# Checks between indirect transfers in a four-layer graph network: at most about ten in flight

## The chip, the cores and the metric

One core of a Trainium2 chip runs the whole program. The metric is the device time of one execution in microseconds (us). The engines are named as the profile names them: PE (TensorE), DVE (VectorE), ACT (ScalarE), POOL (GpSimd) and SP (SyncE, which here only issues DMAs).

## What is computed

Four graph layers run one after the other over the same graph of 12,500 nodes with 64 features and 412,500 edges, which come sorted by their destination. Ahead of each layer the node features are normalised and clipped at zero, and each layer's result is added to them.

```python
h = jnp.maximum(_layernorm(x), 0.0)                    # ahead of each layer
# 1, weighted sum
x = x + jax.ops.segment_sum(h[src] * e, dst, N) @ W.T + b
# 2, pooled edge attributes, by source
seg_sum, seg_max, cnt = ...(edge_attr, src)
x = x + relu(concat([seg_sum, seg_max, seg_sum / max(cnt, 1), u]) @ W1 + b1) @ W2 + b2
# 3, relational
msg = einsum("nd,rdf->rnf", h, weight_r)[etype, src] / deg[dst]
x = x + where(deg > 0, relu(0.2 * h + 0.8 * segment_sum(msg, dst, N)), h)
# 4, attention
e = leaky_relu((z @ attn_l)[src] + (z @ attn_r)[dst])
a = exp(e - segment_max(e, dst)[dst]);  a = a / segment_sum(a, dst)[dst]
x = x + elu(segment_sum(z[src] * a, dst, N))
```

## The kernel before

**Tiling.** The edges are padded and laid out as 128 partitions by J = 3240 columns, and a chunk is L = 60 columns, so there are NCH = 54 chunks of 7,680 edges. The nodes stand in HT = 98 tiles of 128. Rows of a table in DRAM are fetched by indirect transfers that POOL issues: one instruction moves 128 rows, one to each partition, at the addresses in a column of indices. A chunk takes 60 of them.

**Stages, in order.** (1) The features are normalised and stored as `h_table`. (2) The first weighted layer, `gathered_layer("wsum", ...)`, handles chunks 0 to 17: POOL gathers the rows of `h_table` into one of two buffers (`lead_rows`), DVE multiplies by the weights and makes running sums along the edges, ACT turns the result (`wsum_S`) and its queue stores it to `scan_wsum`. Beside that, DVE makes one-hot matrices of the edges' sources and PE counts with them (`wsum_C`), which gives each source its place in a sorted order; the semaphore `oh_used` tells which one-hot buffers PE has read. (3) The sort, `scatter_by_source`, puts the edge attributes into the order of their sources. For each chunk SP loads keys, low bytes and features (lines 773, 774 and 777) once DVE has ranked the chunk before (`ranked`), DVE ranks the edges, PE and ACT look up where each source's run begins, and DVE makes `place_i`; ACT fills `row` (lines 897 to 900); POOL then issues 60 scatters into `by_src` (line 787). (4) The second weighted layer handles chunks 18 to 53 with the pooled layer beside it, which reads `by_src` back (`pool_row`, lines 385 and 386) and makes sums and maxima by source. (5) `first_layers` fetches the ends of the runs (`fetch`, line 957), applies the dense parts of layers 1 and 2 and makes the relational table. (6) The relational layer, its fetch and update, with a scatter of 98 small transfers into `er_start` (line 1403). (7) The attention layer, its fetch and update.

**Order on POOL.** POOL takes its instructions in program order. In `gather` (lines 395 to 406) a chunk waits for its indices (`index_ready`), for its buffer (`turned`) and, in the weighted layers, for `oh_used` (lines 399 and 400), and then issues its 60 gathers (line 403) without a further wait; all 60 raise one semaphore of the buffer, `gathered[s]`. In `issue` (lines 781 to 792) a chunk of the sort waits for `rows_ready` and `place_ready` and issues its scatters. After the scatter with j = 15 it waits until the previous chunk's scatters have landed, and raises `rows_used` (line 792), on which ACT waits before it fills the next chunk's rows (line 898, in `fill_rows`). `fill_rows` is a part of ACT's per-chunk sequence, which also copies the counts between PE's steps; so the chunk's places, and with them DVE's next ranking, come behind it. `fetch` issues 98 gathers, one for each node tile, in seven pieces of TP = 14 with one semaphore each, on which `await_group` and `await_fetch` wait. `gather_lead` issues the first gathers of the two weighted layers' buffers ahead of their stage.

Of the kernel before, what the change touches and what calls it, by code (L numbers as in the profile page):

```python
# [43 lines left out]
def build(nc, x, src, dst, etype, weight, attr, W0, b0, u, W1, b1, W2, b2, Wr, attn_l, attn_r, out, L):  # L44
# [11 lines left out]
    WAYS = 4  # L56
    assert NCH % 6 == 0 and HT % TG == 0 and L % WAYS == 0 and NP > N and NP < 2 ** 15 and WAYS * HT <= 512

# [17 lines left out]
    with ctx:  # L76
# [81 lines left out]
        def group_root(act, g, s_var, s_root):  # L158
# [5 lines left out]

        H = sb("H", [P, HT, D])
        early = ExitStack()
        wt_all = sb("wt_all", [P, J], c=early)
        lead = dict(rows=[sb(f"lead_rows{s}", [P, L, D], c=early) for s in range(2)],
                    gathered=[semaphore(f"lead_gathered{s}") for s in range(2)])

        def gather_lead(pool, s, chunk):

            for j in range(chunk * L, (chunk + 1) * L):
                pool.indirect_dma_start(out=lead["rows"][s][:, j - chunk * L, :], out_offset=None, in_=h_table,
                                        in_offset=bass.IndirectOffsetOnAxis(ap=src_all[:, j:j + 1], axis=0)
                                        ).then_inc(lead["gathered"][s], 16)

# [99 lines left out]
        def gathered_layer(kind, table, width, rows_out, c0, c1, index, counts=None, pooled=False, weights=None,  # L277
# [10 lines left out]
            with ExitStack() as c:  # L288
# [15 lines left out]
                index_ready, index_loaded = sem("index_ready"), sem("index_loaded")  # L304
                gathered = lead["gathered"] if pooled else [semaphore(f"{NAME}_gathered{s}") for s in range(2)]
                stored = [sem(f"stored{s}") for s in range(2)]
# [81 lines left out]
                @block.gpsimd  # L388
                def _(pool):
                    if kind == "att":  # L390
                        pool.wait_ge(key_copied, 1)
                        pool.indirect_dma_start(out=er_first[:], out_offset=None, in_=er_table,
                                                in_offset=bass.IndirectOffsetOnAxis(ap=key_first[:, 0:1], axis=0)
                                                ).then_inc(er_fetched, 16)

                    def gather(i, s):
                        pool.wait_ge(index_ready, 2 * i + s + 1)
                        pool.wait_ge(turned, 2 * i + s + 1)
                        if counts:
                            pool.wait_ge(oh_used, 2 * HG * i + (s * HG + 1 - (HG if pooled else 0)))  # L400
                        pool.sem_inc(issuing, 1)
                        for j in range(L):
                            pool.indirect_dma_start(  # L403
                                out=G[s][:, j, :], out_offset=None, in_=table,
                                in_offset=bass.IndirectOffsetOnAxis(ap=idx[s][:, j:j + 1], axis=0)
                            ).then_inc(gathered[s], 16)

                    with pool.Fori(1 if pooled else 0, NC // 2) as i:
                        for s in range(2):
                            gather(i, s)  # L410
                    if counts and not pooled:
                        pool.wait_ge(turned, NC + 1)
                        gather_lead(pool, 0, c1)
                    if pooled:
                        pool.wait_ge(pstored, 16 + 32 * NC)
                        pool.wait_ge(pstate_ready, NC + 1)
                        fetch(pool, scan_pool, end_src, H, 1, range(EARLY))

                @block.vector
                def _(dve):  # L420
# [92 lines left out]
                    def own(i, s):  # L513
# [8 lines left out]
                            else:  # L522
# [94 lines left out]
                def _(act):  # L617
# [32 lines left out]
                    def own(i, s):  # L650

                            k = 2 * i + s
                            if kind == "att":
                                act.wait_ge(ex_ready, 2 * i + s + 1)
                                nc.scalar.activation(ex[s][:], ex[s][:], ACT.Exp).then_inc(exped, 1)
                            if kind == "rel":
                                act.wait_ge(gathered[s], 16 * L * (i + 1))
# [59 lines left out]
        def scatter_by_source(lead_chunk):  # L717
# [7 lines left out]
            with ExitStack() as c:  # L725
# [28 lines left out]
                loaded = [sem(f"loaded{s}") for s in range(2)]  # L754
                scattered = [semaphore(f"scattered{s}") for s in range(2)]
                (rows_ready, rows_used, split, parted, keys_loaded, matched, ranked, ones_ready, based, snapped, updated, summed,
# [23 lines left out]
                def _(pool):  # L780
                    def issue(k, s, n):

                        pool.wait_ge(rows_ready, k + 3)
                        pool.wait_ge(place_ready, k + 1)
                        pool.sem_inc(issuing, 1)
                        for j in range(L):
                            pool.indirect_dma_start(  # L787
                                out=by_src, out_offset=bass.IndirectOffsetOnAxis(ap=place_i[s][:, j:j + 1], axis=0),
                                in_=row[s][:, j, :], in_offset=None).then_inc(scattered[s], 16)
                            if j == L // 4 and n is not None:  # L790
                                pool.wait_ge(scattered[1 - s], 16 * L * n)
                                pool.sem_inc(rows_used, 1)
# [5 lines left out]
                    gather_lead(pool, 1, lead_chunk)  # L798
                    issue(0, 0, None)
                    with pool.Fori(0, NCH // 2 - 1) as i:  # L800
                        issue(2 * i + 1, 1, i + 1)
                        issue(2 * i + 2, 0, i + 1)
                    issue(NCH - 1, 1, NCH // 2)
                    pool.wait_ge(scattered[0], 16 * L * (NCH // 2))
                    pool.wait_ge(scattered[1], 16 * L * (NCH // 2))

# [142 lines left out]

        fetched = [[semaphore(f"fetched{way}_{n}") for n in range(NPC)] for way in range(2)]  # L950

        EARLY = 2 * TP

        def fetch(pool, rows, end, V, way, tiles_of=range(HT)):

            for h in tiles_of:
                pool.indirect_dma_start(out=V[:, h, :], out_offset=None, in_=rows,  # L957
                                        in_offset=bass.IndirectOffsetOnAxis(ap=end[:, h:h + 1], axis=0)).then_inc(fetched[way][h // TP], 16)

        def await_group(engine, g, way, nth):  # L960

            engine.wait_ge(fetched[way][g * TG // TP], 16 * TP * nth)

        def await_fetch(engine, way, nth):

            for piece in fetched[way]:
                engine.wait_ge(piece, 16 * TP * nth)

# [138 lines left out]
        def first_layers():  # L1107
            with ExitStack() as c:
# [62 lines left out]
                def _(pool):  # L1171
                    nc.gpsimd.iota(iota_g[:], [[1, TG * P]], base=0, channel_multiplier=0,
                                   allow_small_or_imprecise_dtypes=True).then_inc(s_iota, 1)
                    fetch(pool, scan_pool, end_src, VP, 1, range(EARLY, HT))
                    fetch(pool, scan_wsum, end_dst, V, 0)
                    await_fetch(pool, 1, 1)
# [183 lines left out]
        def relation_update():  # L1360
            with ExitStack() as c:
# [32 lines left out]
                def _(pool):  # L1394
# [3 lines left out]
                                   allow_small_or_imprecise_dtypes=True).then_inc(s_node, 1)  # L1398
                    fetch(pool, scan_rel, end_dst, V, 0)
                    for h in range(HT):  # L1400
# [73 lines left out]
        def attention_update():  # L1474
            with ExitStack() as c:  # L1475
# [16 lines left out]
                def _(pool):  # L1492
                    nc.gpsimd.iota(iota_g[:], [[1, TG * P]], base=0, channel_multiplier=0,  # L1493
                                   allow_small_or_imprecise_dtypes=True).then_inc(s_iota, 1)
                    fetch(pool, scan_att, end_dst, V, 1)
                    await_fetch(pool, 1, 2)
# [136 lines left out]
```

## Time and profile before

| | us |
|---|---|
| median of three runs | 17294.72 |
| lowest and highest of them | 17293.91, 17295.41 |
| profiled execution, its time | 17296.44 |
| profiled execution, its span | 17294.7 |

The profile is taken from one execution. Its span runs from the first to the last instruction and is 1.7 us shorter than the time of the same execution. Indirect transfers show as POOL instructions (DMA_INDIRECT); the time from such an instruction's start to the arrival of its data is given as "DMA to landing". The letter q behind an engine (ACTq, SPq, POOLq, PEq) means its queue of instructions, which issues DMAs and raises and awaits semaphores. A wait with the releaser "issue" is one for nothing that the profile shows.

### The profile page before, as it was taken

The page shows a single profiled execution, that of the slowest core. Times are in us where ns is not written, and L with a number is a line of the kernel's source. Part 1 is how long each engine was busy: PE and PEld are TensorE (multiplying, and loading weights), DVE is VectorE, ACT ScalarE, POOL GpSimd, SP SyncE. Part 2 cuts the span into 40 slices and gives each one's busy share as a digit, 9 for nine tenths or more (in the row PEclk, how much of TensorE's full clock was granted, in tenths as well). Part 3 has the DMA queues.
Part 4 walks back from the last instruction along what each step waited for, and adds up shares of the span by engine and source line. Part 5 has one row for each costly group of instructions (what it writes and reads, how often), then busy time and mean ns, then how long its engine had stood idle before and what let it go on. Part 6 is the DMA issues. An engine that isn't in the chain of part 4 may idle for free. (4 is left out here: it accounts for less than half of the span.)

```text
span 17294.7 us, 69907 instructions
## 1 busy us (share of the span) xinstructions
PE 2118.3 (12%) x17889; PEld 1968.5 (11%) x17889; DVE 8578.2 (50%) x7106; ACT 2765.4 (16%) x1894; POOL 12854.0 (74%) x13469
## 2 busy tenths in 40 slices
PE   1222322223222011011500000000010000000001
PEld 1112322222222010011400000000010000000001
DVE  6778988888887677777511111111141222222223
ACT  0001111111111223222311111111110111111111
POOL 6777777777777677777667777777777777777776
PEclk9998666656656555555755555555555555555555
DMA  4212111121211333333322221222131222222222
GB/s 82 54 49 72 68 68 59 68 68 59 68 66 52 99 106 115 111 112 109 109 62 53 54 52 50 54 53 53 49 47 44 50 55 55 55 52 53 55 55 49
DMA packets 613753, 1142.94 MB, mean 66 GB/s; under 512 B 331104, under 2 KB 383041, under 8 KB 571201
## 3 DMA queue, kind: packets, MB, share of 16 engines
q0 software_dynamic: 430432, 388.76, 12.0%
q10 hardware_dynamic: 34560, 436.30, 6.3%
q1 hardware_dynamic: 148704, 317.25, 5.6%
q8 instruction: 21, 0.34, 0.0%
q14 instruction: 36, 0.29, 0.0%
HBM read 617.82 MB, written 523.59 MB: 66 GB/s over the span
## 5 line engine op out<-in xcount | busy, mean ns | idle before, releaser
L403 POOL DMA_INDIRECT rel_G<-rel_table,rel_idx x3240 | 3067.7, 947 | 1086.7 <-issue 987.0
L787 POOL DMA_INDIRECT by_src<-H,sort_place_i x3240 | 3138.6, 969 | 987.5 <-issue 985.7
L403 POOL DMA_INDIRECT att_G<-att_table,att_idx x3240 | 3057.5, 944 | 992.4 <-issue 992.4
L403 POOL DMA_INDIRECT lead_rows<-h_table,wsum_idx x3120 | 2963.5, 950 | 1020.0 <-issue 949.8
L562 DVE SCALAR_TENSOR_TENSOR rel_Gf<-rel_Sf,rel_keep_first,rel_Gf 128x64 f32<-128x64 f32 x54 | 18.1, 334 | 3548.0 <-ACT rel_Gf L659 3548.0
L538 DVE TENSOR_TENSOR_SCAN att_near<-att_near,er_in 128x60 f32<-128x60 f32 x54 | 19.1, 354 | 3009.0 <-DMA att_G<-att_table,att_idx 3009.0
L934 PE MATMUL pG<-sort_cnt,sort_lowT 128*128 128x98 f32 x6480 | 1133.2, 331 | 109.5 <-DVE sort_prod L843 109.5
L934 PEld LDWEIGHTS pG<-sort_cnt,sort_lowT 128*128 128x128 f32 x6480 | 1025.7, 241 | 111.0 <-DVE sort_prod L843 111.0
L706 PE MATMUL wsum_C<-wsum_high,wsum_low 128*128 128x98 fp8e4 x6480 | 563.6, 282 | 3431.2 <-DVE wsum_high L440 3431.2
L706 PEld LDWEIGHTS wsum_C<-wsum_high,wsum_low 128*128 128x128 fp8e4 x6480 | 522.7, 142 | 3472.2 <-issue 3472.2
L439 DVE TENSOR_TENSOR wsum_low<-iota_b,wsum_parts 128x3840 fp8e4<-128x3840 bf16 x216 | 895.8, 4147 | 13.1 <-DVE wsum_parts L431 13.1
L659 ACT COPY rel_Gf<-rel_G 128x3840 f32<-128x3840 f32 x54 | 359.7, 6660 | 2828.2 <-DMA rel_G<-rel_table,rel_idx 2828.2
L836 DVE TENSOR_REDUCE sort_rank<-sort_keys 128x60 f32<-128x7680 int16 x54 | 785.7, 14550 | 1.8
L892 ACT COPY sort_cnt<-pC 128x392 f32<-128x392 f32 x810 | 393.3, 486 | 2402.6 <-PE pC L926 2350.1
L828 DVE TENSOR_TENSOR sort_lowT<-sort_lows,sort_side 128x7680 f32<-128x7680 uint8 x54 | 707.8, 13107 | 0.0
L440 DVE TENSOR_TENSOR wsum_high<-iota_b,wsum_parts 128x2940 fp8e4<-128x2940 bf16 x216 | 692.7, 3207 | 0.0
L843 DVE TENSOR_TENSOR sort_prod<-pG,sort_high 128x392 f32<-128x392 f32 x810 | 453.2, 565 | 462.7 <-PE pG L934 405.9
L926 PE MATMUL pC<-sort_high,sort_low 128*128 128x98 bf16 x3240 | 335.3, 236 | 2757.0 <-DVE sort_lowT L828 1656.8
L665 ACT COPY wsum_S<-wsum_Sf 128x3840 f32<-128x3840 f32 x54 | 363.2, 6725 | 1806.6 <-DVE wsum_Sf L568 1806.6
L926 PEld LDWEIGHTS pC<-sort_high,sort_low 128*128 128x128 bf16 x3240 | 288.2, 122 | 2778.8 <-issue 1666.5
L645 ACT COPY pool_S<-H 128x2880 f32<-128x2880 f32 x72 | 364.4, 5061 | 1237.3 <-DVE H L467 1048.0
L665 ACT COPY att_S<-att_Sf 128x3840 f32<-128x3840 f32 x54 | 399.1, 7390 | 913.9 <-DVE att_Sf L568 913.9
(389 smaller groups left out, 7406.6 us busy)
## 6 DMA issues: line engine op xcount, KB each, us to landing
scan_att<-att_S ACTq DMA_DIRECT2D x54, 1980.0 KB, 6.7
scan_wsum<-wsum_S ACTq DMA_DIRECT2D x54, 1920.0 KB, 6.4
sort_keys<-key_rows SPq DMA_DIRECT2D x54, 1920.0 KB
scan_pool<-pool_S ACTq DMA_DIRECT2D x72, 1440.0 KB, 5.1
scan_rel<-rel_S ACTq DMA_DIRECT2D x54, 1920.0 KB, 6.4
pool_row<-by_src SPq DMA_DIRECT2D x36, 1485.0 KB, 6.2
sort_lows<-low_rows SPq DMA_DIRECT2D x54, 960.0 KB
sort_feat<-in_attr SPq DMA_DIRECT2D x54, 960.0 KB
```

Of the source, the lines that this page charges most:

```text
L403: pool.indirect_dma_start(out=G[s][:, j, :], out_offset=None, in_=table, in_offset=bass.IndirectOffsetOnAxis(ap=idx[s][:, j:j + 1], axis=0 ...
L439: v.tensor_tensor(low[b][:], iota(P), part(0, P), ALU.is_equal, saturate=False)
L440: v.tensor_tensor(high[b][:], iota(HT), part(1, HT), ALU.is_equal, saturate=False).then_inc(oh_ready, 1)
L665: nc.scalar.copy(S[s][:, :, 0:D].rearrange("p j f -> p f j"), Sf[:]).then_inc(taken_out, 1)
L706: last = mm(C[:, w * HT:(w + 1) * HT], low[g % NB][:, j, :], high[g % NB][:, j, :], start=False, stop=False, skip_group_check=True)
L787: pool.indirect_dma_start(out=by_src, out_offset=bass.IndirectOffsetOnAxis(ap=place_i[s][:, j:j + 1], axis=0), in_=row[s][:, j, :], in_off ...
L828: v.tensor_tensor(lowT[:], lows[:].rearrange("p (x j) -> p j x", j=L), own_near.unsqueeze(2).to_broadcast([P, L, P]), ALU.is_equal).then_i ...
L836: v.tensor_reduce(rank[:], keys[:].rearrange("p (x j) -> p j x", j=L), AX, ALU.add).then_inc(ranked, 1)
L843: v.tensor_tensor(prod[n % 2][:], pG[n % 3][:, 0:W].rearrange("p (w h) -> p w h", w=WAYS), high[:, WAYS * g:WAYS * (g + 1), :], ALU.mult). ...
L892: a.copy(cnt[n % 2][:], pC[:, 0:W]).then_inc(snapped, 1)
L926: last = mm(pC[:, w * HT:(w + 1) * HT], low[:, WAYS * g + w, :], high[:, WAYS * g + w, :], start=False, stop=False, skip_group_check=True)
L934: last = mm(pG[n % 3][:, w * HT:(w + 1) * HT], lowT[:, WAYS * g + w, :], cnt[n % 2][:, w * HT:(w + 1) * HT], start=True, stop=True, skip_g ...
```

## The change

It does three things.

First, each semaphore that is raised by indirect gathers, scatters or fetches is replaced by FLIGHT = 3 of them, and transfer j raises number j mod 3. Whoever waits for a whole chunk or piece waits on all three.

Second, POOL checks earlier transfers while it issues. In the weighted gathers and in the sort, ahead of every tenth transfer but the first (j = 10, 20, 30, 40, 50) it waits until as many transfers of the class of j have landed as come before it, the last of which is number j - 3, and raises `issuing`. In a fetch it waits ahead of tile 7 of each piece for tile 4 of that piece, and ahead of a piece for tile 11 of the one before. The gathers of the relational and attention layers and the lead gathers get the three semaphores and no checks.

Third, the gathers of the weighted layers no longer wait for `oh_used`.

```diff
+        FLIGHT, CHECK = 3, 10
+        def await_rows(engine, sems, chunks):
+            for sem in sems:
+                engine.wait_ge(sem, 16 * (L // FLIGHT) * chunks)
...
                     def gather(i, s):
                         pool.wait_ge(index_ready, 2 * i + s + 1)
                         pool.wait_ge(turned, 2 * i + s + 1)
-                        if counts:
-                            pool.wait_ge(oh_used, 2 * HG * i + (s * HG + 1 - (HG if pooled else 0)))
                         pool.sem_inc(issuing, 1)
                         for j in range(L):
+                            if kind == "wsum" and j and j % CHECK == 0:
+                                pool.wait_ge(gathered[s][j % FLIGHT], 16 * (L // FLIGHT) * i + 16 * (j // FLIGHT))
+                                pool.sem_inc(issuing, 1)
                             pool.indirect_dma_start(
                                 out=G[s][:, j, :], out_offset=None, in_=table,
                                 in_offset=bass.IndirectOffsetOnAxis(ap=idx[s][:, j:j + 1], axis=0)
-                            ).then_inc(gathered[s], 16)
+                            ).then_inc(gathered[s][j % FLIGHT], 16)
...
-                            dve.wait_ge(gathered[s], 16 * L * (i + 1))
+                            await_rows(dve, gathered[s], i + 1)
...
-                    def issue(k, s, n):
+                    def issue(k, s, n, earlier):
                         pool.wait_ge(rows_ready, k + 3)
                         pool.wait_ge(place_ready, k + 1)
                         pool.sem_inc(issuing, 1)
                         for j in range(L):
+                            if j and j % CHECK == 0:
+                                pool.wait_ge(scattered[s][j % FLIGHT], 16 * (L // FLIGHT) * earlier + 16 * (j // FLIGHT))
+                                pool.sem_inc(issuing, 1)
                             pool.indirect_dma_start(
                                 out=by_src, out_offset=bass.IndirectOffsetOnAxis(ap=place_i[s][:, j:j + 1], axis=0),
-                                in_=row[s][:, j, :], in_offset=None).then_inc(scattered[s], 16)
+                                in_=row[s][:, j, :], in_offset=None).then_inc(scattered[s][j % FLIGHT], 16)
                             if j == L // 4 and n is not None:
-                                pool.wait_ge(scattered[1 - s], 16 * L * n)
+                                await_rows(pool, scattered[1 - s], n)
                                 pool.sem_inc(rows_used, 1)
...
-        def fetch(pool, rows, end, V, way, tiles_of=range(HT)):
+        def fetch(pool, rows, end, V, way, nth, tiles_of=range(HT)):
             for h in tiles_of:
+                n, at = h // TP, h % TP
+                if at == TG:
+                    pool.wait_ge(fetched[way][n][at % FLIGHT], 16 * in_class[at % FLIGHT] * (nth - 1) + 16 * (at // FLIGHT))
+                if at == 0 and n > 0:
+                    pool.wait_ge(fetched[way][n - 1][TP % FLIGHT], 16 * in_class[TP % FLIGHT] * nth)
                 pool.indirect_dma_start(...).then_inc(fetched[way][n][at % FLIGHT], 16)
```

## Rows read from the trace of the kernel before

**Rows 1.** Busy us of each engine, share of the span, instructions.

```profile
PE 2118.3 (12%) x17889; PEld 1968.5 (11%) x17889; DVE 8578.2 (50%) x7106; ACT 2765.4 (16%) x1894; POOL 12854.0 (74%) x13469
```

**Rows 2.** POOL's groups: line, operation, count | busy, mean ns | idle before, releasers.

```profile
L787 POOL DMA_INDIRECT by_src<-H,sort_place_i x3240 | 3138.6, 969 | 987.5 <-issue 985.7 <-DMA by_src<-H,sort_place_i 1.8
...
L403 POOL DMA_INDIRECT lead_rows<-h_table,wsum_idx x3120 | 2963.5, 950 | 1020.0 <-issue 949.8 <-ACT wsum_idx L669 36.2 <-PEq L699 33.7
```

**Rows 3.** What POOL waited for in the sort: us in total, times, longest.

```profile
POOL by_src L787 <- issue: 985.7, 3234, 0.3
```

**Rows 4.** Line 787: duration min/median/max ns, first and last start.

```profile
L787 POOL DMA_INDIRECT by_src<-H,sort_place_i x3240: 965/969/1010, 1588.0 to 5712.9; - x191
```

**Rows 5.** Timeline of one sort chunk: start, duration, instruction [idle before <-releaser].

```profile
3116.12 0.97 POOL L787 DMA_INDIRECT by_src<-H,sort_place_i  x1 [0.30 <-issue]
...
3121.47 0.30 ACT L899 CAST H<-src_all 128x60 f32 x1 [26.52 <-POOLq L792]
...
3192.57 0.33 SPq L773 DMA_DIRECT2D sort_keys<-key_rows  x1
```

**Rows 6.** Timeline around the first gather of the second weighted layer.

```profile
5748.87 0.24 ACT L669 COPY wsum_idx<-src_all 128x60 int32 x1 [0.67 <-ACT wsum_S L665]
...
5750.04 0.98 POOL L403 DMA_INDIRECT lead_rows<-h_table,wsum_idx  x1 [36.17 <-ACT wsum_idx L669]
```

**Rows 7.** A store in the second chunk; landings of gathers 19, 20, 22, 23; all.

```profile
180.72 0.37 ACTq L667 DMA_DIRECT2D scan_wsum<-wsum_S  x1
...
L403 POOL DMA_INDIRECT lead_rows<-h_table,wsum_idx x1: 944/944/944, 180.4 to 180.4; - x1
...
DMA to landing us min/median/max: 6.1/6.1/6.1
...
DMA to landing us min/median/max: 5.7/5.7/5.7
...
DMA to landing us min/median/max: 3.6/3.6/3.6
...
DMA to landing us min/median/max: 2.7/2.7/2.7
...
DMA to landing us min/median/max: 2.3/2.4/6.6
```

**Rows 8.** Landings of the transfers of tile er_start: min/median/max.

```profile
DMA to landing us min/median/max: 2.1/2.1/16.5
```

**Rows 9.** Timeline of the start of the first weighted layer.

```profile
73.89 0.46 DVE L480 MEMSET wsum_wide<- 128x480 f32 x1
...
80.51 0.51 PE L697 MATMUL wsum_C<-wsum_zero_b 128*128 128x392 bf16 x1 [80.51 <-DVE wsum_zero_b L503]
80.56 10.66 SPq L377 DMA_DIRECT2D key_rows<-H  x1
81.50 1.17 POOL L403 DMA_INDIRECT lead_rows<-h_table,wsum_idx  x1 [33.67 <-PEq L699]
```

**Rows 10.** DMA issues: KB and median us from issue to landing.

```profile
key_rows<-H SPq DMA_DIRECT2D x1, 810.0 KB, 35.3
```

**Rows 11.** Windows: engines busy, granted clock, DMA share, GB/s.

```profile
3195.00:3198.00 3.00, 0.00 (x0) 0.00 (x0) 0.00 (x0) 0.45 (x2) 2.32 (x3) 0.50 1.00 400
...
3204.00:3207.00 3.00, 3.00 (x36) 3.00 (x35) 2.50 (x6) 1.56 (x4) 2.39 (x3) 1.00 0.12 31
```

**Rows 12.** Timeline of SyncE: two of the sort's key loads.

```profile
1635.27 0.34 SPq L773 DMA_DIRECT2D sort_keys<-key_rows  x1
...
2054.66 0.33 SPq L773 DMA_DIRECT2D sort_keys<-key_rows  x1
```

**Rows 13.** Timeline of a pooled chunk: row load, and gather of index 47.

```profile
6182.60 0.33 SPq L385 DMA_DIRECT2D pool_row<-by_src  x1
...
6186.57 0.94 POOL L403 DMA_INDIRECT lead_rows<-h_table,wsum_idx  x1 [0.30 <-issue]
```

**Rows 14.** Landings of a fetch into H: min/median/max us.

```profile
DMA to landing us min/median/max: 2.3/2.5/8.3
```

More of the change, by code:

```diff
@@ L56, in build @@
     WAYS = 4
[L57 removed]
+    assert NCH % 6 == 0 and HT % TG == 0 and L % WAYS == 0 and L % 3 == 0 and NP > N and NP < 2 ** 15 and WAYS * HT <= 512
     h_table = nc.dram_tensor("h_table", [NP, D], F32, kind="Internal").ap()
@@ L168, in build @@
         lead = dict(rows=[sb(f"lead_rows{s}", [P, L, D], c=early) for s in range(2)],
-                    gathered=[semaphore(f"lead_gathered{s}") for s in range(2)])
+                    gathered=[[semaphore(f"lead_gathered{s}_{q}") for q in range(FLIGHT)] for s in range(2)])
         def gather_lead(pool, s, chunk):
@@ L304, in gathered_layer @@
                 index_ready, index_loaded = sem("index_ready"), sem("index_loaded")
-                gathered = lead["gathered"] if pooled else [semaphore(f"{NAME}_gathered{s}") for s in range(2)]
+                gathered = lead["gathered"] if pooled else [
+                    [semaphore(f"{NAME}_gathered{s}_{q}") for q in range(FLIGHT)] for s in range(2)]
                 stored = [sem(f"stored{s}") for s in range(2)]
@@ L416, in _ @@
                         pool.wait_ge(pstate_ready, NC + 1)
-                        fetch(pool, scan_pool, end_src, H, 1, range(EARLY))
+                        fetch(pool, scan_pool, end_src, H, 1, 1, range(EARLY))
                 @block.vector
@@ L754, in scatter_by_source @@
                 loaded = [sem(f"loaded{s}") for s in range(2)]
-                scattered = [semaphore(f"scattered{s}") for s in range(2)]
+                scattered = [[semaphore(f"scattered{s}_{q}") for q in range(FLIGHT)] for s in range(2)]
                 (rows_ready, rows_used, split, parted, keys_loaded, matched, ranked, ones_ready, based, snapped, updated, summed,
@@ L798, in _ @@
                     gather_lead(pool, 1, lead_chunk)
-                    issue(0, 0, None)
+                    issue(0, 0, None, 0)
                     with pool.Fori(0, NCH // 2 - 1) as i:
[L801 to L805, printed above, removed]
+                        issue(2 * i + 1, 1, i + 1, i)
+                        issue(2 * i + 2, 0, i + 1, i + 1)
+                    issue(NCH - 1, 1, NCH // 2, NCH // 2 - 1)
+                    for s in range(2):
+                        await_rows(pool, scattered[s], NCH // 2)
                 @block.vector
@@ L945, in _ @@
                                 look_up(t, g, n)
-        fetched = [[semaphore(f"fetched{way}_{n}") for n in range(NPC)] for way in range(2)]
+        fetched = [[[semaphore(f"fetched{way}_{n}_{q}") for q in range(FLIGHT)] for n in range(NPC)] for way in range(2)]
+        in_class = [len(range(q, TP, FLIGHT)) for q in range(FLIGHT)]
         EARLY = 2 * TP
-        def fetch(pool, rows, end, V, way, tiles_of=range(HT)):
+        def fetch(pool, rows, end, V, way, nth, tiles_of=range(HT)):
             for h in tiles_of:
+                n, at = h // TP, h % TP
[3 more added lines that the diff above has]
+                    pool.wait_ge(fetched[way][n - 1][TP % FLIGHT], 16 * in_class[TP % FLIGHT] * nth)
                 pool.indirect_dma_start(out=V[:, h, :], out_offset=None, in_=rows,
-                                        in_offset=bass.IndirectOffsetOnAxis(ap=end[:, h:h + 1], axis=0)).then_inc(fetched[way][h // TP], 16)
+                                        in_offset=bass.IndirectOffsetOnAxis(ap=end[:, h:h + 1], axis=0)
+                                        ).then_inc(fetched[way][n][at % FLIGHT], 16)
         def await_group(engine, g, way, nth):
-            engine.wait_ge(fetched[way][g * TG // TP], 16 * TP * nth)
+            for q in range(FLIGHT):
+                engine.wait_ge(fetched[way][g * TG // TP][q], 16 * in_class[q] * nth)
         def await_fetch(engine, way, nth):
             for piece in fetched[way]:
-                engine.wait_ge(piece, 16 * TP * nth)
+                for q in range(FLIGHT):
+                    engine.wait_ge(piece[q], 16 * in_class[q] * nth)
         class Carry:
```

12 lines of the change are left out of this document (6 added, 6 removed).

## The prediction

> **What bounds the kernel now.** First the busy line of the page: GpSimd (POOL) is busy 74% of the span, more than any other engine [rows 1]. Next the groups of POOL: what fills it is the issue of indirect transfers of 128 rows, one instruction each. A scatter of the sort is busy 0.969 us and the mean wait before it is 987.5 us / 3240 = 0.305 us, so one takes 1.274 us and a chunk of 60 takes 76.4 us; a weighted gather takes 0.950 + 0.304 = 1.254 us, a chunk 75.2 us [rows 2]. Third the waits of POOL in the sort: 3234 of 3240 scatters wait for "issue", never over 0.3 us [rows 3], and six for a landing, 1.8 us in all [rows 2]. So no other engine holds POOL up there, and a microsecond by which POOL is held comes out at the end. Not one stall shows at the 107 waits that stand between these scatters in the code (54 at the heads of chunks, 53 in mid chunk): **a wait that is already met fits into the 0.3 us gap and costs nothing**.
>
> **The sequencer runs ahead.** The scatters start at 1588.0 us and the last at 5712.9 us [rows 4], so chunk 20 starts at 1588.0 + 1200 x 1.2735 = 3116.2 us, and a scatter starts there [rows 5]. In the code the signal of line 792 stands behind the 16th scatter of the chunk, yet ScalarE is released by it at 3121.47 us, while the fifth is being made. POOL's sequencer is therefore some 12 transfers ahead of POOL's own work. A check on the eleventh transfer (index 10) that wants index 7 landed is reached long before index 7 has begun. It will wait in every chunk; the question is only whether the two transfers still queued (8 and 9) cover it.
>
> **Price of one check.** From release to the first transfer of an idle POOL: ScalarE's copy ends at 5748.87 + 0.24 = 5749.11 us, the gather that waits for it starts at 5750.04 us [rows 6], so 0.9 us. The check wants the transfer three places back, so it is free if landing + 0.9 us stays under three periods: 3.76 us for gathers, 3.82 us for scatters. Otherwise POOL loses landing + 0.9 - 3.8 us. Undisturbed gathers land 2.4 us after their start (median) [rows 7] and scatters 2.1 us (median of the small scatter of er_start, the nearest row) [rows 8]: 3.3 and 3.0 us, free. A gather that starts 0.3 us before a 1920 KB store is issued lands after 6.1 us, the next ones after 5.7, then 3.6 and 2.7 us (third left out) [rows 7]; such a one costs up to 3.1 us.
>
> On this the Trainium skill, page "DMA: Bandwidth & Descriptors", section "Anatomy of one DMA — SWDGE (gpsimd) path", says that a transfer issued by GpSimd costs about 2.0 us fixed plus its bytes at 436 GB/s; that is an estimate of 2.1 us for these sizes, at which all checks are free. The trace agrees for a lone transfer and not beside a store. By the page the sum below would hold the first term alone.
>
> **Part by part.**
>
> *Dropped wait for counts.* In the first weighted layer POOL's first gather starts at 81.50 us, released by TensorE at 80.51 us; without that wait the last condition is the memset that ends at 73.89 + 0.46 = 74.35 us, and + 0.9 gives 75.3 us [rows 9]. **-6 us.** Elsewhere that wait ends nothing in the trace; in the second layer the first gather waits for the index copy [rows 6].
>
> *First chunk.* The big key_rows store is issued at 80.56 us and takes 10.66 us to issue [rows 9]; it lands 35.3 us after its issue [rows 10], so until 116 us small packets are in the way. With the start at 75.3 us, checks 10 and 20 fall into it, and neither landing is shown. Nearest row: 16.5 us, the longest landing of a scatter near a table store of small elements [rows 8]; bounds 0 and (116 - 84 + 0.9 - 3.8) = 29 us for the first check. I take 12 us twice, 2 x (12 + 0.9 - 3.8) = **+18 us**, range 0 to 40.
>
> *Other chunks of the first layer.* The second chunk starts at 81.5 + 75.2 = 156.7 us, its store comes at 180.72 us, 24 us in, beside index 19 to 23 [rows 7]; the checks ask for 7, 17, 27, 37, 47. **0.**
>
> *Sort.* Here the change moves something that no line of the diff names. Today the release of line 792 comes 3121.47 - 3116.12 = 5.3 us into the chunk; SyncE issues the next three loads (keys, lows, features: 3840 KB) at 3192.57 us, 71.1 us later and right at the head of the next chunk [rows 5]; from then the DMA engines are full for about 9 us (share 1.00 at 3195 us, 0.12 from 3204 us) [rows 11]. VectorE's ranking stands between release and loads and has no other lock, so the distance of 71.1 us stays. After the change the sequencer gets past index 10 only when index 7 (start 8.9 us) has landed, then dispatches 10 to 15 and three waits; their dispatch time D is not in the trace. Bounds 0 and 6 x 1.27 = 7.6 us; I take 1 us, since a sequencer that keeps 12 ahead is no slow one. Release: 8.9 + 2.1 + D + 0.2 = 12.2 us. Loads of the next chunk: 12.2 + 71.1 - 76.4 = 6.9 us after its head, just before index 7. So index 7 now lands late, after 5.9 us (between 6.1 and 5.7 [rows 7]; three loads last longer than one store, so no less). Stall 5.9 + 0.9 - 3.8 = 3.0 us. It settles: release at 8.9 + 5.9 + 1.2 = 16.0, period 79.4, loads at 16.0 + 71.1 - 79.4 = 7.7 us, index 7 again 1.2 us behind them. The loads move in from later places at 69.9 us a chunk (1635.27 to 2054.66 us for six) [rows 12], and the one at 2054.66 us is 8.2 us behind the head of the seventh chunk (1588.0 + 6 x 76.41 = 2046.5 us). There the signal catches them: they stand at about 7.7 us from the seventh chunk on, and the last two chunks have none. (54 - 6 - 2) x 3.0 = 138, and the first six, in which the loads move past one check or another at about 2.5 us: 15. **+153 us**; 2.3 to 3.8 us each makes 106 to 175.
>
> *Pooled layer.* The row load is issued at 6182.60 us, 4.0 us (three gathers) before index 47 starts at 6186.57 us [rows 13], and check 50 asks for 47. By the pattern of rows 7 it lands between 2.7 and 3.6 us; I take 3.2: 0.3 us x 34 = 10, and the chunks at either end, where the loads stand elsewhere, four checks at 2.3: **+20 us**, range 5 to 40.
>
> *Fetches.* Four fetches with 13 checks each; landings are 2.5 us (median) and at most 8.3 us [rows 14], so a disturbed check costs up to 8.3 + 0.9 - 3.8 = 5.4 us. I take half of one, **+3 us**, range 0 to 16 (three). The threefold waits of VectorE, ScalarE and POOL at chunk ends are counted at nothing: ScalarE had idled 26.5 us at the release [rows 5]; on POOL the gap takes them, at most 0.2 us x 53 = 11 us if it does not.
>
> **Sum.** -6 + 18 + 153 + 20 + 3 = +188 us on the profiled execution's 17296.4 us gives 17484.4; the median of the runs shown is 1.7 us under that execution, so **17483 us**, 1.1% slower. By the ends of the terms (0 or 40, 106 or 175, 0 or 15, 5 or 40, 0 or 16, beside the -6): 17400 to 17575.
>
> **Rivals.**
>
> *The loads slip past the check* (14%). If D is over 3.6 us, the loads come over half a microsecond behind the start of index 7; if that transfer is then ahead of them, check 10 is free, and 138 us go: 17345 us. For it: D is unseen. Against: it needs 0.6 us for each dispatch, and at over 7 us the loads hit check 20 instead.
>
> *Every check is free, not slower* (11%). Place: the landing that the check wants. If it stays under 2.9 us beside the loads, since at most 10 transfers now compete, only the 6 us at the start are left: 17289 us. Against: the 6.1 us fall on the first transfer behind the store, which had none queued before it [rows 7].
>
> *Faster* (5%). If the crowded queue of writes is what makes a scatter take 0.969 us where a gather takes 0.950 [rows 2], and the thinned one lets it go, 3240 x 0.019 = 62 us come back, with the 6 us at the start: 17227 us. For it: nothing else in the two instructions differs but their direction. Against: that difference is there in each scatter, with few in flight or many [rows 4].
>
> *Every check empties POOL* (8%). If a release by a landing needs over 1.4 us instead of 0.9, all 312 checks of gathers and fetches lose the excess. At 1.8 us: 312 x 0.4 = 125, and 52 x 0.9 in the sort, 170 on top: 17655 us.
>
> **How the numbers follow.** The forecast has 62%, and its own range is 17400 to 17575 us. With the loads that slip past (14%) it is 76%, less than 8 in 10, so the range reaches on to the free checks (11%): 17285 to 17580 us, 87%. About 0.2%, 35 us, is what a measurement of this kernel can tell from no change. Faster by more than that: 5%. Within: the free checks and 3 of the slipping loads' 14, 14%. Slower: 81%.
>
> **What would show it.** Right: POOL's scatters wait for "DMA by_src" about 46 times some 3 us, one for each chunk, at the eleventh scatter; ScalarE's release 11 us later in the chunk; key loads about 8 us into it; the gathers of the pooled layer short stalls at index 50; the first gather at 75 us. Wrong: a scatter group with issue waits alone (then the landing or the restart is mispriced), or many stalls of equal length in the first layer (then the restart is dearer). If the loads stand elsewhere than 7 to 9 us, it was D.

## The result, and the profile after

The changed kernel took 17476.7 us (median of six runs, 17469.3 to 17480.6); the kernel before took 17297.0 us beside it. The ratio is 1.0103, 95% interval 1.0090 to 1.0116: 1.0% slower, 180 us. The profiled execution took 17465.5 us with a span of 17463.8 us, 169 us more than the one of before; it was the shortest of the changed kernel's, 11 us under their median, and the account below is made against it.

POOL's work is the same, only its idle time grew. First its busy line on the page, then its two changed groups (columns as in [rows 2]; the scatters are line 799 now, the gathers line 412), then what POOL waited for (total us, times, longest): in the sort, and in the second weighted layer's gathers.

Busy line of the page:

```profile
PE 2114.4 (12%) x17889; PEld 1964.5 (11%) x17889; DVE 8576.3 (49%) x7106; ACT 2764.4 (16%) x1894; POOL 12858.1 (74%) x13469
```

Groups of POOL:

```profile
L799 POOL DMA_INDIRECT by_src<-H,sort_place_i x3240 | 3137.6, 968 | 1090.4 <-issue 970.2 <-DMA by_src<-H,sort_place_i 120.2
...
L412 POOL DMA_INDIRECT lead_rows<-h_table,wsum_idx x3120 | 2967.6, 951 | 1077.8 <-issue 919.9 <-DMA lead_rows<-h_table,wsum_idx 94.0 <-ACT wsum_idx L678 36.3
```

Waits of POOL, in the sort and then in the second layer:

```profile
POOL by_src L799 <- issue: 970.2, 3183, 0.3
POOL by_src L799 <- DMA by_src<-H,sort_place_i: 120.2, 57, 4.4
...
POOL lead_rows L412 <- issue: 612.8, 1920, 1.0
POOL lead_rows L412 <- DMA lead_rows<-h_table,wsum_idx: 51.2, 119, 2.4
```

The busy time is as in [rows 1] (12858.1 against 12854.0 us). The scatters' idle time rose from 987.5 to 1090.4 us, and 120.2 us of it, 57 times, is now ended by a landing. A met wait shows as a gap of 0.3 us, so what is lost is 120.2 - 57 x 0.3 = **103 us**. In the second layer 119 such waits total 51.2 us, which is 15.5 us over the gap, and the "issue" row holds gaps of up to 1.0 us, where none over 0.3 us was to be expected.

The starts of the stages on POOL's timeline, in us, give the account; the fifth column is what the stretch that ends there added, the last what the prediction had for it:

| on POOL's timeline | before | after | later by | added | forecast |
|---|---|---|---|---|---|
| first weighted gather | 81.50 | 75.29 | -6.2 | -6.2 | -6 |
| first scatter of the sort | 1588.02 | 1605.96 | 17.9 | +24.1 | +18 |
| second layer's first gather | 5750.04 | 5870.05 | 120.0 | +102.1 | +153 |
| first pooled fetch | 8330.70 | 8490.58 | 159.9 | +39.9 | +20 |
| first relational gather | 8697.20 | 8856.70 | 159.5 | -0.4 | +3, all fetches |
| relational fetch | 12784.45 | 12949.86 | 165.4 | +5.9 | 0 |
| first scatter into er_start | 12912.51 | 13081.95 | 169.4 | +4.0 | |
| end of the span | 17294.7 | 17463.8 | 169.1 | -0.3 | 0 |

Two neighbouring chunks of the sort tell most of it. The first starts at 3177.85 us, the second at 3254.24 us. From the timeline, in order of time: head, index 7, loads, index 10 and ScalarE's release of the one, and then of the other.

```profile
3177.85 0.97 POOL L799 DMA_INDIRECT by_src<-H,sort_place_i  x1 [0.30 <-issue]
...
3186.77 0.97 POOL L799 DMA_INDIRECT by_src<-H,sort_place_i  x1 [0.31 <-issue]
...
3187.56 0.33 SPq L782 DMA_DIRECT2D sort_keys<-key_rows  x1
...
3190.59 0.97 POOL L799 DMA_INDIRECT by_src<-H,sort_place_i  x1 [0.30 <-issue]
...
3192.57 0.30 ACT L911 CAST H<-src_all 128x60 f32 x1 [24.56 <-POOLq L804]
...
3254.24 0.97 POOL L799 DMA_INDIRECT by_src<-H,sort_place_i  x1 [0.30 <-issue]
...
3263.16 0.97 POOL L799 DMA_INDIRECT by_src<-H,sort_place_i  x1 [0.30 <-issue]
...
3263.59 0.33 SPq L782 DMA_DIRECT2D sort_keys<-key_rows  x1
...
3269.65 0.97 POOL L799 DMA_INDIRECT by_src<-H,sort_place_i  x1 [2.97 <-DMA by_src<-H,sort_place_i]
...
3272.11 0.30 ACT L911 CAST H<-src_all 128x60 f32 x1 [28.05 <-POOLq L804]
```

What stands right behind the check in the code, the raising of `issuing`, in the second chunk, from the view of its line (duration in ns, first and last start):

```profile
L798 POOLq EVENT_SEMAPHORE  x1: 17/17/17, 3268.9 to 3268.9; - x1
```

In the first chunk the loads come 0.79 us behind the start of index 7 (3187.56 against 3186.77 us): index 10 starts on time, 12.74 us into the chunk, and the release comes at 14.7 us. In the second they come 0.43 us behind it (3263.59 against 3263.16): its landing lets the check go only at 3268.9 us, 5.7 us after its start, POOL idles 2.97 us, and the release comes at 17.9 us. **Along POOL's timeline 31 of the 54 chunks stalled**: three of the first four by 2.5 to 3.5 us at indices 40, 30 and 20, as the loads moved in past these checks (the sweep), and then 28 at index 10, by 3.3 us on average, in an irregular alternation with 20 that did not stall. In these 48 chunks the loads stood 8.1 to 11.0 us behind the head; those up to 9.4 us went with a stall, those from 9.7 us on without.

### The profile page after: what moved, and what is told of

The parts are those of the page before. It is cut to its first block and busy times, and to the rows that moved or that the text cites. A ratio compares the mean times of both kernels' runs of the same rounds, so it can differ in the third digit from the quotient of the medians.

```text
span 17463.8 us, 71078 instructions
## 1 busy us (share of the span) xinstructions
PE 2114.4 (12%) x17889; PEld 1964.5 (11%) x17889; DVE 8576.3 (49%) x7106; ACT 2764.4 (16%) x1894; POOL 12858.1 (74%) x13469
## 5 line engine op out<-in xcount | busy, mean ns | idle before, releaser
L799 POOL DMA_INDIRECT by_src<-H,sort_place_i x3240 | 3137.6, 968 | 1090.4 <-issue 970.2
```

The costliest lines, as they stand in the source:

```text
L799: pool.indirect_dma_start(out=by_src, out_offset=bass.IndirectOffsetOnAxis(ap=place_i[s][:, j:j + 1], axis=0), in_=row[s][:, j, :], in_off ...
```

## The experiments

The kernel before took 17321 us beside the first four and 17294 us beside the last four, so ratios to it are compared. Stalls are read from the row of POOL's scatters: time that ended with a landing, less 0.3 us for each time.

**The signal ahead of the check.**

```diff
-                            if j == L // 4 and n is not None:
+                            if j == 9 and n is not None:
                                 await_rows(pool, scattered[1 - s], n)
                                 pool.sem_inc(rows_used, 1)
```

> All checks stay; only the wait for the previous chunk and the signal to ScalarE move in the sort from behind scatter 15 to behind scatter 9, so ahead of the check at 10. Theory (the check is dear because the signal behind it places the key loads beside the transfer that it asks for): the release comes about 1 us into the chunk, the key loads about 4 us ahead of the next head, index 7 lands after 2.2 us, and no chunk stalls but those of the sweep at the beginning (about 10 us together). Sort 90 us shorter than in the changed kernel, 17385 us. Rival (a check costs by itself, by emptying POOL's queue): stalls stay, 17477 us.

Measured: ratio 1.0047 (1.0033 to 1.0060), the 1.0051 of the theory, not the 1.0103 of the rival. Stalls are 32.1 - 45 x 0.3 = 18.6 us. All 270 checks of the sort are in place; what made them dear was where the loads stood. The theory had about 10 us, all in the sweep of the first chunks; beyond it 16 chunks still lost 0.1 to 1.1 us at index 10, some 8 us together. From the view of the scatters' line (what ended POOL's waits: us, times):

```profile
  DMA by_src<-H,sort_place_i: 32.1, 45
```

And from the timeline a load and a release:

```profile
3228.36 0.33 SPq L782 DMA_DIRECT2D sort_keys<-key_rows  x1
...
3230.70 0.30 ACT L911 CAST H<-src_all 128x60 f32 x1 [21.87 <-POOLq L804]
```

The chunk of this load starts at 3228.87 us: release at 1.8 us, load 0.5 us ahead of the head, 9.4 us before index 7.

**The signal right behind the check.**

```diff
-                            if j == L // 4 and n is not None:
+                            if j == 10 and n is not None:
```

> The signal of the sort moves from behind scatter 15 to behind scatter 10, right behind the check. Theory: of the 3.2 us from check to signal that the changed kernel shows, five dispatches of 0.53 us go, the loads come 2 to 2.6 us earlier, 7 to 8 us into the chunk and always ahead of index 7, and every chunk stalls by about 3.2 us instead of 28 of 54: 46 x 3.2 + 9 = 156 us over the sort without checks, 17530 us. Rival (the dispatch time is not what lets some chunks go free): as the changed kernel, 17477 us.

Measured: ratio 1.0113 (1.0097 to 1.0128); the median, 17514.3 us, is 129 us over the kernel without checks in the sort (below). Stalls are 159.1 - 67 x 0.3 = **139 us**, against 103 in the changed kernel, and **all 47 chunks from the sixth to the last that has a load stall at index 10**, by 2.8 us on average. The loads stand 5.9 to 8.6 us into the chunk, always ahead of index 7. The theory holds; it had the single stall at 3.2 us, 0.4 too much. The line's view:

```profile
  DMA by_src<-H,sort_place_i: 159.1, 67
```

The timeline of a chunk that stalls: loads, index 7, index 10, release; and the release of the chunk that starts at 5715.36 us, has no loads and doesn't stall.

```profile
3267.55 0.33 SPq L782 DMA_DIRECT2D sort_keys<-key_rows  x1
...
3269.68 0.97 POOL L799 DMA_INDIRECT by_src<-H,sort_place_i  x1 [0.30 <-issue]
...
3276.47 0.96 POOL L799 DMA_INDIRECT by_src<-H,sort_place_i  x1 [3.28 <-DMA by_src<-H,sort_place_i]
...
3276.55 0.30 ACT L911 CAST H<-src_all 128x60 f32 x1 [28.54 <-POOLq L804]
...
5727.28 0.30 ACT L911 CAST H<-src_all 128x60 f32 x1 [23.76 <-POOLq L804]
```

**The signal later.**

```diff
-                            if j == L // 4 and n is not None:
+                            if j == 19 and n is not None:
```

> The signal of the sort moves from behind scatter 15 to behind scatter 19. Theory: four more dispatches of 0.53 us, release at 16.5 us, loads about 11 us into the chunk, 2 us behind the start of index 7 and 10 us ahead of index 17: neither check stalls, only the sweep of the first chunks is left (about 9 us). 17477 - 93 = 17384 us. Rival (a later release only moves the stall to the check at 20): stalls of 2 to 3 us at index 20 in most chunks, 17480 us or more.

Measured: ratio 1.0045 (1.0031 to 1.0058), as the theory has it (1.0050). Stalls are 24.2 - 30 x 0.3 = 15.2 us; two chunks stalled at index 10 by 3.4 us, seven by 0.2 to 0.4 us, and at index 20 only one in the sweep. The line's view, and the timeline of one chunk with its head at 3227.73 us (index 7, loads, index 10, release):

```profile
  DMA by_src<-H,sort_place_i: 24.2, 30
```

```profile
3236.66 0.97 POOL L799 DMA_INDIRECT by_src<-H,sort_place_i  x1 [0.30 <-issue]
...
3237.87 0.33 SPq L782 DMA_DIRECT2D sort_keys<-key_rows  x1
...
3240.49 0.97 POOL L799 DMA_INDIRECT by_src<-H,sort_place_i  x1 [0.30 <-issue]
...
3243.96 0.30 ACT L911 CAST H<-src_all 128x60 f32 x1 [25.63 <-POOLq L804]
```

The loads come at 10.1 us, 1.2 us behind index 7 (3236.66 us); index 10 starts on time at 3240.49 us. A chunk that doesn't stall releases ScalarE at 11.9 us with the signal behind 10 (5727.28 - 5715.36), at 14.3 us at the earliest behind 15 and at 16.2 us behind 19: 4.3 us for nine dispatches, **0.48 us each**.

**No checks in the sort.**

```diff
-                            if j and j % CHECK == 0:
+                            if False:
                                 pool.wait_ge(scattered[s][j % FLIGHT], ...)
```

> No checks in the sort; those of the weighted gathers and the fetches stay. Theory: the sort's scatters take 4125 us again as before the change (102 us less than in the changed kernel), key loads at the head of the chunk, 17375 us. Rival (the three semaphores of the sort cost part of it): a sort still 20 us or more longer than before.

Measured: ratio 1.0034 (1.0021 to 1.0048; the theory's 17375 us is 1.0045), stalls 3.4 - 11 x 0.3 = 0.1 us. The rival falls: from the first scatter to the last pass 4134 us, 9 more than before, but in this execution the gathers of the relational and the attention layer, which never had checks, take 9 and 7 us longer too. So the checks of the sort cost 0.7% of the 1.0%, within the two intervals, and the signal-at-9 and -at-19 kernels come within 0.13% of this one.

**No checks at all.**

```diff
-                            if kind == "wsum" and j and j % CHECK == 0:
+                            if False:
...
-                if at == TG:
+                if False:
```

Beside these, the checks of the sort and those at the pieces' heads in the fetch are out too.

> The three semaphores and the dropped wait for counts stay; all checks in gathers, sort and fetches go. Theory (only checks that have to wait cost): no transfer of POOL waits for a landing; -6.2 us at the start, +3.4 us for the first two gathers, which then stand beside VectorE's conversions: 3 us faster than before, which the measurement calls the same. Rival (waiting on three semaphores instead of one costs at the chunk ends): 20 us or more slower than before, with longer gaps at the heads of chunks.

Measured: ratio 1.0003 (0.9994 to 1.0012), no different from before, as the theory has it. No weighted gather waits for a landing any more, and the longest issue gap of them is 0.3 us again (POOL's waits: us, times, longest):

```profile
POOL lead_rows L412 <- issue: 949.9, 3117, 0.3
```

**Six classes, so that each check asks six places back.**

```diff
-        FLIGHT, CHECK = 3, 10
+        FLIGHT, CHECK = 6, 10
```

> Six semaphores instead of three for gathers and scatters (fetches keep three), so each check asks for the transfer six places back and POOL has five more queued while it waits. Theory: a check is then free up to a landing of 6 x 1.27 - 0.85 = 6.8 us, which beside loads and stores (6.1 us at most) never comes; only the first chunk still waits, some 8 us at index 10 and a few at 20. About 15 us slower than before, 85% or more of the loss gone with all checks in place. Rival (the number of checks costs, or fewer in flight make each transfer slower): as the changed kernel, 1.0% slower than before.

Measured: ratio 1.0015 (1.0006 to 1.0024), 26 us where 15 were expected; the rival, that the number of checks costs, falls. The sort has 23 waits of 0.3 us, so no stall there (one gap of 0.6 us stands in the "issue" row). What is left stands in the first chunk, with three waits instead of two, 13.9 us without the gaps; with the first two gathers and the earlier start that is 11 us, the low end of the interval. The fetches keep three semaphores, and the relational fetch is 5 us longer here, as in every kernel with its checks (3 to 5 us; 0.2 us without any check). The rest isn't accounted for: the profiled execution took 17343.7 us, the longest of the eleven and 24 us over their median, so its trace holds more than the 26 us. The line's view and the timeline:

```profile
  DMA by_src<-H,sort_place_i: 7.0, 23
```

```profile
99.07 0.94 POOL L412 DMA_INDIRECT lead_rows<-h_table,wsum_idx  x1 [8.51 <-DMA lead_rows<-h_table,wsum_idx]
...
116.29 0.94 POOL L412 DMA_INDIRECT lead_rows<-h_table,wsum_idx  x1 [5.03 <-DMA lead_rows<-h_table,wsum_idx]
...
129.72 0.94 POOL L412 DMA_INDIRECT lead_rows<-h_table,wsum_idx  x1 [1.24 <-DMA lead_rows<-h_table,wsum_idx]
```

**The second layer's last check one transfer later.**

```diff
-                            if kind == "wsum" and j and j % CHECK == 0:
+                            if kind == "wsum" and (j in (10, 20, 30, 40, 51) if pooled else j and j % CHECK == 0):
```

> In the second weighted layer alone the last check of a chunk moves from index 50 to 51; it then asks for index 48. In the changed kernel index 51 starts 0.71 us late in 31 chunks (22 us). Theory (the dispatch of 51 is slow by its place in the code, 1.9 us, and shows since the check at 50 has used up POOL's lead): with 50 and 51's code passed before the check, no gap at 51 or 52 beyond the check's own wait; stalls at 51 by the landing of 48, 0 to 1 us. Rival (the first transfer but one behind a check that had to wait comes late): a gap of 0.7 us at index 52 in each chunk. The time differs by 20 us at most; the rows decide.

Measured: ratio 1.0150 (1.0136 to 1.0164), 0.5% over the changed kernel, where 20 us at most had been expected. Index 51 now starts 3.3 to 3.9 us late in 30 chunks. The timeline of one chunk: the store that ScalarE issues, index 48, index 51 and 52; then the raising of `issuing` behind the check, from the view of its line.

```profile
6171.73 0.34 ACTq L656 DMA_DIRECT2D scan_pool<-pool_S  x1
...
6171.77 0.94 POOL L412 DMA_INDIRECT lead_rows<-h_table,wsum_idx  x1 [0.30 <-issue]
...
6179.15 0.94 POOL L412 DMA_INDIRECT lead_rows<-h_table,wsum_idx  x1 [3.94 <-issue]
...
6180.39 0.94 POOL L412 DMA_INDIRECT lead_rows<-h_table,wsum_idx  x1 [0.30 <-issue]
```

```profile
L411 POOLq EVENT_SEMAPHORE  x1: 17/17/17, 6176.9 to 6176.9; - x1
```

The store is issued 0.04 us before index 48 starts, so this check asks for the one transfer that the store hits in full: it lands 5.1 us after its start (6171.77 to 6176.9). In the changed kernel the check at 50 asks for 47, which starts 1.2 us ahead of the store and lands after some 3.2 us, and it loses about 0.3 us. On the question itself: index 52 follows 51 without a gap, so the rival falls. And from the raise behind the check to the start of 51 pass 2.25 us, where in the sort from the raise to index 10 pass 0.8 us (3268.9 to 3269.65). The slow dispatch belongs to the transfer at index 51, wherever the check stands: with the check ahead of it, it comes after the landing and adds 1.5 us to the loss, which the theory had placed before the check. In the layer's first two chunks, the first pass of the loop, those 2.25 us are 0.75 us.

**The wait for the counts put back.**

```diff
                         pool.wait_ge(turned, 2 * i + s + 1)
+                        if counts:
+                            pool.wait_ge(oh_used, 2 * HG * i + (s * HG + 1 - (HG if pooled else 0)))
                         pool.sem_inc(issuing, 1)
```

> The changed kernel with the wait for the counts put back. Theory (dropping it gives nothing net): the first gather starts at 81.5 us, the first two gathers take 0.95 us instead of 3.0 and 2.3, the checks at 10 and 20 wait 6 to 7 and 9 to 10 us, and the second chunk starts at 172 us as without the wait; same time as the changed kernel, 1.0% over before. Rival (6 us are gained through): the second chunk starts 6 us later, at 178 us.

Measured: ratio 1.0100 (1.0085 to 1.0116), the same as the changed kernel.

```profile
81.25 1.17 POOL L414 DMA_INDIRECT lead_rows<-h_table,wsum_idx  x1 [33.63 <-PEq L710]
...
82.73 0.95 POOL L414 DMA_INDIRECT lead_rows<-h_table,wsum_idx  x1 [0.30 <-issue]
...
101.28 0.94 POOL L414 DMA_INDIRECT lead_rows<-h_table,wsum_idx  x1 [7.62 <-DMA lead_rows<-h_table,wsum_idx]
...
174.46 0.94 POOL L414 DMA_INDIRECT lead_rows<-h_table,wsum_idx  x1 [0.30 <-issue]
```

The first gather comes 6.0 us later than in the changed kernel, the second chunk (174.46 us) 2.2 us later than there (172.26); the theory had 172 us, the rival 178. Two thirds of the gain are gone within one chunk: 3.2 us in the first two gathers, the rest at the checks.

## Why the prediction was right or wrong

The time was met within 7 us, and the main mechanism held: the release moves the loads, and the checks then wait for a transfer beside them. But that closeness is partly luck: the sort was put 51 us too high, the second weighted layer 20 us too low, the first 6 us, and 6 us came from a stage that was put at nothing. Against the profiled execution, from which these differences come, the sum of +188 us was 19 too high.

**The price of a check was right.** A met wait costs nothing (the 20 chunks that did not stall keep their 0.3 us gap at index 10; 1.0003 with the semaphores split and no checks at all), a check beside a load costs landing plus restart less three periods. In the chunk shown, 5.7 + 0.78 - 3.82 = 2.7 us, which is the 2.97 us of idle less the gap of 0.3. The prediction had 3.0; the mean of the 28 is 3.35, as index 7 landed after 5.7 to 7.1 us (5.9 was taken) and the restart is 0.78 us (0.9 was taken). The estimate from the Trainium skill, page "DMA: Bandwidth & Descriptors", section "Anatomy of one DMA — SWDGE (gpsimd) path", 2.1 us for such a transfer, fits the chunks with no load near (2.2 us from the start of index 7 to the raise behind the check) and doesn't hold beside the loads: 5.7 us here, and the measurement decides.

**The hidden move was right.** Nothing in the diff says that the key loads move; the release that stands behind the check draws them from the head of the chunk to 8.1 to 11.0 us behind it, and the forecast had 7.7. The three kernels that move only the signal show that this is the cause: the same checks cost 19, 139, 103 and 15 us with the signal behind index 9, 10, 15 and 19.

**The step that failed is the dispatch time D**, from the check to the signal, taken as 1 us out of bounds of 0 and 7.6. From the raise behind the check to ScalarE's release pass 3.2 us (3268.9 to 3272.11 us), 3.0 in the prediction's terms, which add 0.2 for the release: 0.48 us for each of the six scatters, and the waits. So the loads stand some 1.5 us later than forecast, and the step built on D, that they settle, fails with it. By the prediction's own sum a chunk that goes free and releases at 14.3 us puts the next loads at 14.3 + 71.1 - 76.4 = 9.0 us, where they catch index 7; one that stalls releases at 18.5 us on average in a chunk of 79.8 us and puts them at 9.8 us, past the border between 9.4 and 9.7. The releases measured are 14.3 to 14.9 us and 17.9 to 19.2 us, and the distance from release to loads, which the prediction held at 71.1, wavers between 69.7 and 72.7 us and decides the rest: behind a free chunk 16 of 19 stall, behind a stalled one 12 of 28. Hence 28 stalls at index 10 and not 46, 94 us, with 9 in the first four chunks. The rival that the loads slip past had its threshold at 3.6 us; D stayed under it, and still 20 of 48 chunks went that way. With the signal right behind the check, 0.8 us from raise to release where the forecast had 1.2, the trace shows 139 us of stall, and at index 10 a stall in each of 47 chunks in a row: the forecast's own case, put at 153.

**The other rivals** fall by the rows above. The checks aren't free: 31 waits of the scatters end with a landing after 2.8 us and more. The thinned queue gives nothing back: the scatters are busy 3137.6 us against 3138.6. And the restart is 0.78 us, not over 1.4.

**First layer.** Two stalls of 9 us were forecast in the first chunk on one far row, 16.5 us; they are 8.9 and 9.8 us (9.22 and 10.08 us of idle), luck again, as that row left the first of them anywhere from 0 to 29 us. Not forecast: the first two gathers take 3.00 and 2.28 us, 3.4 more than others; and 16 chunks lose 0.1 to 0.3 us at index 51. The changed kernel's start:

```profile
74.61 1.81 DVE L506 CAST H<-src_all 128x3240 int16<-128x3240 int32 x1
...
75.29 3.00 POOL L412 DMA_INDIRECT lead_rows<-h_table,wsum_idx  x1 [27.52 <-DVEq L499]
...
76.33 1.84 DVE L507 TENSOR_SCALAR H<-src_all 128x3240 int32<-128x3240 int32 x1
...
78.21 1.85 DVE L509 CAST H<-H 128x3240 uint8<-128x3240 int32 x1
...
78.60 2.28 POOL L412 DMA_INDIRECT lead_rows<-h_table,wsum_idx  x1 [0.30 <-issue]
...
100.08 0.94 POOL L412 DMA_INDIRECT lead_rows<-h_table,wsum_idx  x1 [9.22 <-DMA lead_rows<-h_table,wsum_idx]
...
122.33 0.94 POOL L412 DMA_INDIRECT lead_rows<-h_table,wsum_idx  x1 [10.08 <-DMA lead_rows<-h_table,wsum_idx]
```

**Second layer.** The stalls at index 50 were forecast at 10 us and came to 10.8 (0.1 to 1.6 us in 32 chunks), those at other checks in the end chunks at 9 and came to 9.7. What was missing is index 51: 0.71 us in each of 31 chunks, **22 us**, the gap of 1.0 us in the "issue" row. One chunk of the changed kernel: the store, index 50 and index 51.

```profile
6166.56 0.34 ACTq L656 DMA_DIRECT2D scan_pool<-pool_S  x1
...
6169.33 0.94 POOL L412 DMA_INDIRECT lead_rows<-h_table,wsum_idx  x1 [0.53 <-issue]
...
6171.29 0.94 POOL L412 DMA_INDIRECT lead_rows<-h_table,wsum_idx  x1 [1.02 <-issue]
```

The check at 50 uses up the lead of POOL's sequencer, and a slow dispatch that the lead had always covered comes to light. With six places back, where the lead stays, 51 is not late.

**Fetches.** Put at 3 us. POOL waits there for landings 11 times, 18.8 us, so 15.5 us are lost on POOL. In the pooled and weighted fetches nothing of it comes out (-0.4 us), as POOL then waits less for others: 11.3 us instead of 15.2 for the store of `scan_pool`, and 91.3 instead of 99.7 for the relational layer's first indices (the rows below). Only the 4 us of the relational fetch come out.

**Relational layer.** Put at nothing, and no check stands there, yet it adds 5.9 us. They are busy time of the gathers, not idle time. Before, and after:

```profile
L403 POOL DMA_INDIRECT rel_G<-rel_table,rel_idx x3240 | 3067.7, 947 | 1086.7 <-issue 987.0 <-ACT rel_idx L633 99.7
...
L412 POOL DMA_INDIRECT rel_G<-rel_table,rel_idx x3240 | 3073.3, 949 | 1078.5 <-issue 987.1 <-ACT rel_idx L642 91.3
```

In both traces each of these gathers that takes over 1.1 us overlaps one operation of VectorE that comes once a chunk, `rel_wide`; there are 30 of them before and 52 after. One of the changed kernel:

```profile
9024.16 0.66 DVE L534 TENSOR_TENSOR rel_wide<-dst_all 128x472 f32 x1
9024.43 1.20 POOL L412 DMA_INDIRECT rel_G<-rel_table,rel_idx  x1 [0.30 <-issue]
```

The kernel with no checks at all has 49 such gathers and 4 us of it (4057.7 against 4053.8 us from first gather to last), so it is not the checks. What shifts VectorE's operation against the gathers stays open; the threefold waits at the chunk ends, which the prediction counted at nothing, are not excluded.

## What to carry to other kernels

A wait inserted ahead of a signal delays the signal, and whatever the signal starts moves with it: look where those transfers will land before counting the wait as met. A check on a transfer in flight is free here while its landing and the restart stay within the periods from that transfer to the one that waits, so ask for one further back rather than checking less often. Beside a store of 1.4 MB one place changed the landing that a check waits for from 3.2 to 5.2 us, and its loss from 0.3 to some 2 us, with 1.5 us more for the slow dispatch behind it. And a lead that a queue has built up hides costs that show only when something takes the lead away.

## What the runs showed beyond that

- POOL's sequencer needs 0.48 us to pass on an indirect scatter, against 1.27 us that POOL needs to make it. That is how it gets twelve ahead, and what a signal behind some of them takes once a check has used the lead up.
- The loads stay about a border, and the stalls alternate without a period. The border is narrow: a transfer that starts up to 0.47 us before the loads are issued costs its check 2.7 us and more, one 0.7 us before costs 0.1 to 0.4 us (with the signal behind 19), one from 0.8 us on nothing.
- Beside VectorE's three conversions of 3,240 columns (1.8 us each) the first two gathers take 3.00 and 2.28 us instead of 1.17 and 0.95 when they start after them. The Trainium skill, page "SBUF — State Buffer", section "SBUF: two separate sides", says that VectorE, in some kinds of operation, and GpSimd share a pair of ports as an exclusive lock, held for a whole instruction. The rows agree with it (the first gather ends 0.1 us after the second conversion), though no run here tells it from another cause. The gathers beside `rel_wide` in the relational layer are the same picture on a smaller scale.
- One dispatch in a weighted chunk, that of index 51, takes about 1.5 us longer than the others, in both buffers' code, but not in the first two chunks of a layer, the first pass of its loop. The cause stays open.
